# Attention over 16 images: subtracting the column maximum of unstored score tiles on VectorE instead of TensorE

## The edit

28 of the 32 direct tiles (all but the first four of column 0) lose the product L741. VectorE now adds the spread negated maximum to the scores while it moves them from their bank to `prob`, right after it has taken the tile's maximum, two steps ahead; ScalarE's exponential then runs in SBUF, and the bank is free after VectorE's addition instead of after the exponential. Once a column, ScalarE copies the spread maximum from `ps_bc` to one half of the new buffer `max_all`, which VectorE reads for stored and direct tiles alike. The broadcasts of columns 2, 3 and 4 move from steps 37, 53 and 70 to 34, 52 and 64.

```diff
--- before.py
+++ after.py
@@ -104,13 +104,14 @@
 AT_FIRST_ROWS, AT_FIRST_HALVES = 62, 80
 AT_CHUNK_MAX = (85, 13, 31, 49, 57)
 AT_ROWS = (86, 14, 32, 50, 60)
-AT_BROADCAST = (1, 16, 37, 53, 70)
+AT_BROADCAST = (1, 16, 34, 52, 64)
 AHEAD = 2
 AT_MEAN, AT_VAR, AT_LN = 13, 16, 18
 AT_XHAT = (21, 31, 41, 51, 61)
 FINISH = AT_XHAT[-1] + 6
 PROLOGUE = AT_ADD_VALUES[0]
 SMALL = 7
+FIRST_SUBTRACTED = 4
 
 
 class Plan:
@@ -136,11 +137,14 @@
 
         self.directs = sum(self.direct(g) for g in range(STEPS))
         self.stored = STEPS - self.directs
-        self.direct_rank, self.stored_rank = {}, {}
+        self.direct_rank, self.less_rank, self.sub_rank = {}, {}, {}
         for g in range(STEPS):
-            rank = self.direct_rank if self.direct(g) else self.stored_rank
+            if self.direct(g):
+                self.direct_rank[g] = len(self.direct_rank)
+            rank = self.sub_rank if self.subtracts(g) else self.less_rank
             rank[g] = len(rank)
-        self.stored_before = [sum(not self.direct(g) for g in range(j * NT)) for j in range(NC)]
+        self.subs, self.lesses = len(self.sub_rank), len(self.less_rank)
+        self.subs_before = [sum(self.subtracts(g) for g in range(j * NT)) for j in range(NC)]
         self.last_use = [max(self.step[t, NC - 1] for t in range(c * CT, min(NT, (c + 1) * CT))) for c in range(NC)]
 
 
@@ -195,6 +199,11 @@
     def direct(self, g):
         return not self.stores(self._tile[g])
 
+    def subtracts(self, g):
+
+        j, m = divmod(g, NT)
+        return not self.direct(g) or j > 0 or m >= FIRST_SUBTRACTED
+
     def rows_at(self, b, n, i):
 
         if not 0 <= i < STEPS:
@@ -216,6 +225,8 @@
         tile = emitted[x]
         if self.stores(tile):
             return "kept", self.kept_rank[tile] - back * self.stored
+        if self.subtracts(self.step[tile]):
+            return "sub", self.sub_rank[self.step[tile]] - back * self.subs
         return "exp", self.step[tile] - back * STEPS
 
     def before_in_bank_1(self, i, first, tail):
@@ -295,6 +306,7 @@
         nmax = sb("nmax", [P, CT])
         nmax_rows = sb("nmax_rows", [P, CT, 2], F32R)
         max_rows = sb("max_rows", [P, 2, BANK], F32R)
+        max_all = sb("max_all", [P, 2, BANK])
         val = sb("val", [D1, BANK])
         hid = sb("hid", [D1, BANK])
         rden = sb("rden", [P, CT])
@@ -426,6 +438,12 @@
                 act.activation(max_rows[0:2, j % 2, 0:width(j)], ps_1[0:2, 0:width(j)], ACT.Copy).then_inc(
                     sem("max_rows_done"), 1)
 
+            def copy_max(b, j):
+
+                act.wait_ge(sem("bc_ready"), b * NC + j + 1)
+                reached(act, sem("sub_done"), b * plan.subs + plan.subs_before[max(j - 1, 0)])
+                act.activation(max_all[:, j % 2, 0:width(j)], ps_bc[:, 0:width(j)], ACT.Copy).then_inc(sem("max_all_done"), 1)
+
             def keep(b, tile):
 
                 w = width(tile[1])
@@ -436,13 +454,13 @@
 
             def exponentials(b, g):
                 w = width(g // NT)
-                if plan.direct(g):
+                if not plan.subtracts(g):
                     r = plan.direct_rank[g]
-                    act.wait_ge(sem("less_max_done"), b * plan.directs + r + 1)
+                    act.wait_ge(sem("less_max_done"), b * plan.lesses + plan.less_rank[g] + 1)
                     reached(act, sem("values_done"), b * STEPS + plan.prob_freed_by[r] + 1)
                     src = ps_s[plan.order[plan.tile(g)] % BANKS]
                 else:
-                    act.wait_ge(sem("sub_done"), b * plan.stored + plan.stored_rank[g] + 1)
+                    act.wait_ge(sem("sub_done"), b * plan.subs + plan.sub_rank[g] + 1)
                     src = probs(g)
                 act.activation(probs(g)[:, 0:w], src[:, 0:w], ACT.Exp).then_inc(sem("exp_done"), 1)
 
@@ -485,6 +503,8 @@
                 if n is not None and i == AT_ROWS[0] + 1:
                     rows_of_max(n, 0)
                 if b is not None:
+                    if i in AT_BROADCAST:
+                        copy_max(b, AT_BROADCAST.index(i))
                     exponentials(b, i)
                 for image, tile in plan.rows_at(b, n, i - 1):
                     keep(image, tile)
@@ -562,8 +582,13 @@
 
             def less_max(b, g):
                 j, w = g // NT, width(g // NT)
-                dve.wait_ge(sem("bc_ready"), b * NC + j + 1)
-                dve.tensor_tensor(probs(g)[:, 0:w], probs(g)[:, 0:w], ps_bc[:, 0:w], ALU.add).then_inc(sem("sub_done"), 1)
+                dve.wait_ge(sem("max_all_done"), b * NC + j + 1)
+                src = probs(g)
+                if plan.direct(g):
+                    reached(dve, sem("values_done"), b * STEPS + plan.prob_freed_by[plan.direct_rank[g]] + 1)
+                    src = ps_s[plan.order[plan.tile(g)] % BANKS]
+                dve.tensor_tensor(probs(g)[:, 0:w], src[:, 0:w], max_all[:, j % 2, 0:w], ALU.add).then_inc(
+                    sem("sub_done"), 1)
 
             def residual(b, j):
 
@@ -670,7 +695,7 @@
                 if image is not None:
                     if plan.direct(g):
                         unit_max(image, plan.tile(g))
-                    else:
+                    if plan.subtracts(g):
                         less_max(image, g)
                 for k in range(NC):
                     image = n if k == 0 else b
@@ -720,6 +745,8 @@
                 kind, n = plan.bank_freed_by(k)
                 if kind == "exp":
                     reached(pe, sem("exp_done"), b * STEPS + n + 1)
+                elif kind == "sub":
+                    reached(pe, sem("sub_done"), b * plan.subs + n + 1)
                 else:
                     reached(pe, sem("kept_done"), b * plan.stored + n + 1)
                 if t == 0:
@@ -745,7 +772,7 @@
 
                 w = width(j)
                 pe.wait_ge(sem("max_rows_done"), b * NC + j + 1)
-                reached(pe, sem("sub_done"), b * plan.stored + plan.stored_before[j])
+                reached(pe, sem("max_all_done"), b * NC + j)
                 pe.matmul(ps_bc[:, 0:w], ones_all[:, :], max_rows[:, j % 2, 0:w], start=True, stop=True).then_inc(
                     sem("bc_ready"), 1)
 
@@ -822,7 +849,7 @@
                 if b is not None and i in AT_BROADCAST:
                     broadcast_max(b, AT_BROADCAST.index(i))
                 image, g = plan.ahead(b, n, i, AHEAD - 1)
-                if image is not None and plan.direct(g):
+                if image is not None and not plan.subtracts(g):
                     less_max(image, g)
                 image, g = plan.ahead(b, n, i, AHEAD)
                 if image is not None and plan.direct(g):
```

## The computation

```python
def _L0_conv_ref(x, Wp, bp, W1, b1, W2, b2):
    ...
    x = x + pos_enc[None]
    xf = x.reshape(b, h * w, d)                       # 16 x 2304 x 96
    scores = jnp.einsum('bnd,bmd->bnm', xf, xf)
    attn = jax.nn.softmax(scores, axis=-1)
    out = jnp.einsum('bnm,bmd->bnd', attn, xf)
    out = jax.nn.relu(out @ W1 + b1) @ W2 + b2
    out = out.reshape(b, h, w, d) + x
    mean = jnp.mean(out, axis=(1, 2, 3), keepdims=True)
    var = jnp.var(out, axis=(1, 2, 3), keepdims=True)
    return (out - mean) * jax.lax.rsqrt(var + EPS)
```

## Where the time went without the edit

| What | Value |
|---|---|
| Measured time, median of 3 runs | 7725.85 us (7725.44 to 7727.73) |
| The profiled execution: its own time, its span | 7736.72 us, 7734.9 us |
| TensorE (PE) busy over the span | 6979.2 us, 90% |
| VectorE (DVE) busy over the span | 5560.6 us, 72% |
| ScalarE (ACT) busy over the span | 4293.2 us, 56% |
| TensorE's granted clock, slices 1 to 13 of 40, and 14 to 40 | 0.9 or more of full speed, 0.5 |

### Its profile

The page is one execution under the profiler, slowest core; times in us unless marked ns, Lnnn a source line. Parts: engine busy times, 40 slices in busy tenths (PEclk is TensorE's granted clock), DMA queues, the critical chain, the costliest instruction groups (busy, mean ns, idle before and its releaser), DMA issues.

```text
span 7734.9 us, 278365 instructions
## 1 busy us (share of the span) xinstructions
PE 6979.2 (90%) x108322; PEld 5489.4 (71%) x108322; DVE 5560.6 (72%) x19650; ACT 4293.2 (56%) x16020; POOL 175.3 (2%) x189
## 2 busy tenths in 40 slices
PE   8999999999999588888888888889999999999998
PEld 5655565556555477777777777778888888888887
DVE  5767776777677466666666666668888888888887
ACT  4555655565555255555555555555555555555555
POOL 1000000000000000000000000000000000000000
PEclk9999999999999555555555555555555555555555
DMA  1111111111111100000000000001111111111111
GB/s 24 19 23 19 26 26 23 19 26 26 23 19 18 28 16 17 16 17 16 17 16 17 16 17 16 17 23 57 53 56 55 54 56 55 56 55 56 55 56 54
DMA packets 481024, 244.85 MB, mean 32 GB/s; under 512 B 317407, under 2 KB 451423, under 8 KB 479169
## 3 DMA queue, kind: packets, MB, share of 16 engines
q1 hardware_dynamic: 480804, 242.66, 13.0%
HBM read 143.48 MB, written 99.09 MB: 31 GB/s over the span
## 4 chain that ended last, share of the span: by engine, by line
PE 43%; DVE 15%; ACT 5%; issue 3%; DMA 0%; ACTq 0%; DVEq 0%
PE ps_rz L1210 10%; PE ps_rz L1214 7%; PE ps_rz L1212 6%; DVE new L1120 5%; DVE h_hi L1122 5%; ACT z L1062 5%; DVE kept L1116 5%; PE ps_n L1210 4%; PE ps_g L1233 4%; PE ps_n L1212 3%; PE ps_n L1214 3%; PE ps_g L1252 2%; PE ps_n L1198 1%; PE ps_n L1199 1%; PE ps_n L1200 1%
## 5 line engine op out<-in xcount | busy, mean ns | idle before, releaser
L1210 PE MATMUL ps_rz<-h_hi,wh_hi 97*128 97x16 f16 x18432 | 1594.2, 177 | 576.0 <-DVE h_hi L1122 502.3
L1210 PEld LDWEIGHTS ps_rz<-h_hi,wh_hi 97*128 97x128 f16 x18432 | 1230.9, 104 | 1101.9 <-DVE h_hi L1122 1094.0
L1112 DVE TENSOR_TENSOR_SCAN ps_n<-r,ps_n 96x128 f32<-96x128 f32 x2304 | 978.3, 425 | 1033.4 <-ACT r L1059 1033.4
L1212 PE MATMUL ps_rz<-h_hi,wh_lo 97*128 97x16 f16 x18432 | 1540.1, 174 | 0.0
L1049 ACT ACTIVATE hist<-state 96x64 f32<-96x64 f32 x2304 | 735.5, 319 | 1060.1 <-DVE state L1124 1060.1
L1212 PEld LDWEIGHTS ps_rz<-h_hi,wh_lo 97*128 97x128 f16 x18432 | 1253.1, 106 | 0.0
L1214 PE MATMUL ps_rz<-h_lo,wh_hi 96*128 96x16 f16 x18432 | 1209.4, 176 | 0.0
L1210 PE MATMUL ps_n<-h_hi,wh_hi 97*128 97x16 f16 x9216 | 1085.9, 188 | 0.0
L1212 PE MATMUL ps_n<-h_hi,wh_lo 97*128 97x16 f16 x9216 | 1085.9, 188 | 0.0
L1059 ACT ACTIVATE r<-ps_rz 96x64 f32<-96x64 f32 x2304 | 520.9, 226 | 621.5 <-PE ps_rz L1214 621.5
L730 PE MATMUL ps_s<-x_lo,q_hi 96*128 96x512 f32 (+1 forms) x1440 | 856.6, 595 | 6.0 <-DVE x_lo L535 4.7
(11 more groups left out here) (157 smaller groups left out, 16968.5 us busy)
## 6 DMA issues: line engine op xcount, KB each, us to landing
state_scratch<-hist SPq DMA_DIRECT2D x288, 192.0 KB, 2.1
xw<-xhat_scratch SPq DMA_DIRECT2D x288, 96.0 KB, 1.9
h_fw<-state_scratch SPq DMA_DIRECT2D x144, 192.0 KB, 2.8
h_rv<-state_scratch SPq DMA_DIRECT2D x144, 192.0 KB, 2.7
xT<-in_xT SPq DMA_DIRECT2D x16, 864.0 KB, 17.0
x_raw<-in_x SPq DMA_DIRECT2D x16, 864.0 KB, 5.6
x_scratch<-norm SPq DMA_DIRECT2D x16, 864.0 KB, 5.1
xhat_scratch<-xhT SPq DMA_DIRECT2D x16, 864.0 KB, 16.4
```

The costliest lines, as they stand in the source:

```text
L1112: dve.tensor_tensor_scan(out=pairs, data0=r[c][:, :, :].rearrange("d c e -> d (c e)"), data1=pairs, initial=0.0, op0=ALU.mult, op1=ALU.add ...
L1210: pe.matmul(out, wh_hi[:, w, :], h_hi[c][:, cols], start=False, stop=False, skip_group_check=True)
L1212: pe.matmul(out, wh_lo[:, w, :], h_hi[c][:, cols], start=False, stop=False, skip_group_check=True)
```

## On the chip

The kernel needs nearly the same time, 0.25% less.

The changed kernel takes 7706.70 us (median of 9 runs, 7703.44 to 7716.98) against 7727.64 us for the kernel before (9 runs): 20.9 us less, a ratio of 0.9975 with a 95% interval of 0.9966 to 0.9983. The forecast was 7636 us.

What follows compares the result with a forecast made beforehand. The prediction took TensorE to bound the attention: 7725.85 us, less 107 for products taken off TensorE, plus 17 for VectorE's crowding and the longer chain, gave 7636 us, with 7585 to 7710 us for 8 times in 10.

Steps and rivals of the forecast that it cites:

- TensorE sets the pace: In the attention TensorE is the limit, busy 155.46 of 160 us, against 114.23 for VectorE and 94.44 for ScalarE.
- a product is worth the 0.24 us by which it delays the next matmul: Attention: 28 products an image leave TensorE at 0.24 us each, saving 6.7 us an image, 107 us in all.
- 17 us: Attention: about 1 us an image taken back for stalls where VectorE is full and for the longer chain to the maximum.
- The copy lies beside the path: ScalarE in the attention: five copies an image at up to 0.597 us, under 3 us on some 90, off the path.
- the longer chain to the spread maximum: Product, copy, then first addition can stall VectorE; counted within about 1 us an image, 17 us in all.
- VectorE's crowded stretches: Additions meeting full stretches (1104 to 1112: 7.96 of 8 us busy) delay exponentials and banks; within the 17 us.
- The price of VectorE's subtractions: Attention: 28 additions of 512 columns at about 0.677 us, 19 us an image, bringing VectorE to 127 of 145 us.
- The granted clock stays at its upper level: Attention: TensorE's busy time was taken at the full granted clock; no time was set aside for falls.
- the forecast's 152: Attention before the change: 253 products in 1200 us, 32 to an image, give 7.9 images, about 152 us for one.
- VectorE's load, the strongest way to a slower kernel: Half of VectorE's added 19 us an image falls where it sets the pace: 7771 us; slower by over 0.2%, chance 0.09.

## Afterwards

### Why the forecast had the direction and missed the size

**Main cause.** The move of 28 products an image from TensorE to VectorE brought what was forecast, and the copy of the maximum that makes it possible took three quarters of that back. With the copy, its wait, the SBUF operand and the earlier broadcasts in place but the products left on TensorE, the kernel took 7793.88 us, 66.5 us more than the 7727.39 us of the kernel before. With the products moved as well it took 7706.70 us, 87 us less. 66.5 - 87 = -21 us is the measured change.

**TensorE sets the pace and a product is worth the 0.24 us by which it delays the next matmul: held in size, in part by luck.** The forecast was 107 us from the spacing of the starts, less 17 us for all that the change adds; the move of the products alone gives 87 us. By the product's mean duration of 465 ns it would have been 208 us. But the 87 us have VectorE's additions in them, whose price no run separates, and TensorE doesn't set the pace alone: cutting VectorE's work on 28 maxima an image won 30 us in the kernel before, with TensorE's work unchanged.

**The copy lies beside the path, with under 3 us on ScalarE's some 90 an image: this step failed.** The forecast priced the five copies by ScalarE's busy time and put the longer chain to the spread maximum into the 17 us, together with VectorE's crowded stretches; copy and operand alone cost 66.5 us. ScalarE works through its list in order, and the copy stands in it until TensorE's broadcast comes: at the start of an image ScalarE waited 1.31 us for it, the exponential behind it came late, and TensorE idled 0.99 us for the bank. With the copy and its wait alone, VectorE reading PSUM as before, the kernel was 0.49% slower than the kernel before, about 38 us. Some two thirds of that, 1.6 of 2.3 us an image, were lost at the first of the five copies. With the copy behind that exponential the changed kernel took 7705.85 us instead of 7706.70, no gain: the next exponential then came late, and the granted clock fell more often (15 times instead of 13).

**The price of VectorE's subtractions: right for the new ones, and blind to the old ones.** The 28 new additions take 679 ns against 677 forecast. The forecast didn't see that the change moves an operand of the 58 old subtractions from PSUM to SBUF, and that VectorE and GpSimd then hold each other up. That was 0.37%, about 29 us (falls of the clock included, see below), between the kernel with the copy alone and the one whose subtractions read PSUM again. With GpSimd's additions cut short the changed kernel took 0.9922 of the time of the kernel before instead of 0.9975; the kernel before gained only 0.07% by the same cut. In all VectorE was busy for 127 us an image, as forecast; an image of the kernel before takes 154.7 us from broadcast to broadcast, and not the forecast's 152, which entered VectorE's share alone.

Here is one such meeting. The timeline of the changed kernel, VectorE and then GpSimd:

```profile
1430.17 1.12 DVE L590 TENSOR_TENSOR kept_half<-kept_half,max_all 128x256 f32<-128x256 f32 x1
...
1430.01 1.00 POOL L399 TENSOR_TENSOR xp<-x_raw,pos 128x384 f32<-128x384 f32 x1 [23.76 <-DVE pre L601]
```

And of the kernel before, where the same addition of GpSimd ran beside the same subtraction:

```profile
1441.03 0.41 DVE L566 TENSOR_TENSOR kept_half<-kept_half,ps_bc 128x256 f32<-128x256 f32 x1
...
1440.86 1.01 POOL L387 TENSOR_TENSOR xp<-x_raw,pos 128x384 f32<-128x384 f32 x1 [24.13 <-DVE pre L576]
```

The subtraction that reads two SBUF operands starts 0.16 us into GpSimd's addition and takes 1.12 us; the one with an operand in PSUM takes 0.41 us under the same addition.

**The granted clock stays at its upper level: the forecast had no term for it, and here it failed.** It reckoned throughout with the full clock of the kernel before. In the changed kernel the clock fell to half 13 times in the 16 images. Three images of the changed kernel in a row, from broadcast to broadcast:

```profile
1135.72:1288.11 152.39, 143.36 (x564) 86.30 (x563) 127.34 (x310) 93.83 (x187) 11.62 (x10) 1.00 0.15 24
1288.11:1441.99 153.88, 144.90 (x565) 87.03 (x563) 127.41 (x310) 93.83 (x187) 11.62 (x10) 0.99 0.15 24
1441.99:1596.47 154.48, 146.12 (x564) 88.09 (x563) 127.42 (x310) 93.80 (x187) 11.62 (x10) 0.98 0.14 23
```

The length comes first in each row, the clock after the busy times. The work is the same; the image without a fall took 152.39 us, and the mean of 14 images in a row is 153.66. So the falls cost about 1.27 x 16 = 20 us (an estimate), as much as the measured gain. They are no third term beside 66.5 and 87: the kernel with the copy alone has 8 of them, and its images took 159.4 us with one and 158.3 without, about 9 us in all. With VectorE's subtractions reading PSUM again, the copy still made, there was none.

**VectorE's load, the strongest way to a slower kernel (9.5 us lost an image against 6.7 won): it did not come about, and its own price stays open.** With VectorE's additions paid, the move won 87 us. Taking about 13 us of work an image off VectorE won 37 us in the changed kernel and 30 us in the kernel before, so VectorE's work counted already before the change; how much the 28 additions take from the 87 us no run separates.

The range of 7585 to 7710 us held the time near its upper end; the gain was 21 us instead of about 92.

### What to carry to other kernels

Price a small helper instruction by what it waits for and by what stands behind it in its engine's list, not by its busy time: five copies of 0.6 us an image cost 38 us in all, most of it at one of the five. When a copy moves an operand from PSUM to SBUF, look at every instruction that will read the copy, and at what GpSimd does meanwhile: two SBUF operands on VectorE and work on GpSimd slowed each other, and cost 29 us here. A kernel with the overhead alone, the main part of the change left out, told the gain (87 us) from its price (66 us) in one run. And where a program repeats the same work, compare repeats with and without a fall of the clock within one trace: here that gave the clock's price, some 20 us.

### What the runs showed of the hardware

VectorE with two SBUF operands and GpSimd slowed each other. With the copy alone, subtractions of 512 columns rose from a mean of 677 to 706 ns and those of 256 from 412 to 453 ns, and GpSimd's addition of 512 columns from 1276 to 1498 ns. The Trainium skill, "SBUF — State Buffer", section "SBUF: two separate sides", states that VectorE and GpSimd share a pair of ports as an exclusive lock, held for the whole instruction, and that a VectorE instruction with two SBUF inputs takes it against a GpSimd instruction that reads SBUF. The traces agree: 1.12 us for a subtraction that started second and ended 0.28 us after GpSimd's addition, 0.41 us with one input in PSUM.

The granted clock also moved. In the kernel before it was at its upper level (2.4 GHz) through the attention, from 66 us on; in the changed kernel it fell to the lower one (1.2 GHz) for short stretches, 13 times: 5 times in column 1 and 8 times around the end of an image. In column 1 TensorE waits for ScalarE's `val` just before, and longer than in the kernel before (800 to 2000 us: total, times, longest; first the kernel before, then the changed one):

```profile
PE ps_v L774 <- ACT val L451: 12.5, 8, 1.6
...
PE ps_v L801 <- ACT val L469: 17.6, 8, 2.2
```

The falls around the end of an image came with the SBUF operand and GpSimd's work: 8 with the copy alone, none with the subtractions back on PSUM, none with GpSimd's work cut. Stretches of the changed kernel with GpSimd's work cut; TensorE's idle time lies in the first, the second follows it, and the third and fourth are the same six steps of two images:

```profile
541.60:546.90 5.30, 3.10 (x10) 1.37 (x9) 3.60 (x11) 5.24 (x9) 0.00 (x0) 1.00 0.01 2
546.90:550.30 3.40, 3.40 (x8) 1.88 (x7) 2.06 (x5) 0.40 (x1) 0.00 (x0) 0.50 0.00 0
...
541.60:557.30 15.70, 13.50 (x39) 7.47 (x38) 10.43 (x25) 9.86 (x18) 0.00 (x0) 0.89 0.00 1
694.00:708.10 14.10, 11.90 (x39) 6.67 (x38) 10.25 (x25) 9.87 (x18) 0.00 (x0) 1.00 0.00 1
```

TensorE had been idle for 5.30 - 3.10 = 2.20 us and had just started again when its clock fell to half, and the six steps took 1.6 us longer than in the next image, where the clock stayed up after the same idle time. In the run with the copy behind the exponential the clock fell at this place in 13 of 16 images:

```profile
396.60:412.30 15.70, 13.50 (x39) 7.49 (x38) 10.40 (x25) 9.84 (x17) 0.00 (x0) 0.89 0.00 1
```

That is 8 images more than in the changed kernel, 8 x 1.6 = 13 us by these rows, against 6 falls fewer around the ends of images, of 1.2 to 2.1 us each. An image without a fall took 151.8 us in that run and 152.4 in the changed kernel. So the copy's new place won about 0.5 us an image at a like clock, 9 us in all, and the falls took some 6 us of that back (estimates); no run here took the clock out alone.
